# One fused kernel on one core: how the operations at the two ends of the attention stage are ordered on the five engines

**Profile.** The page is one execution under the profiler, slowest core; times in us unless marked ns, Lnnn a source line. Parts: engine busy times, 40 slices in busy tenths (PEclk is TensorE's granted clock), DMA queues, the critical chain, the costliest instruction groups (busy, mean ns, idle before and its releaser), DMA issues.

```text
span 1703.3 us, 27189 instructions
## 1 busy us (share of the span) xinstructions
PE 1633.5 (96%) x9318; PEld 1316.6 (77%) x9318; DVE 1162.8 (68%) x2767; ACT 989.0 (58%) x2329; POOL 403.7 (24%) x606
## 2 busy tenths in 40 slices
PE   6799998899999999999999799999999999999999
PEld 4588766667777777777776478878999999999998
DVE  7799865768787878777766448767565656565643
ACT  5688843777777777787877545534242424242432
POOL 5788620222222222222221102020202020101010
PEclk9899998989999999999999799999999999999999
DMA  7122233434444444444344515666746464646451
GB/s 306 60 82 82 86 124 77 129 71 129 99 127 100 126 100 125 103 122 110 95 97 112 198 51 204 247 223 246 257 158 252 161 248 169 247 173 248 173 198 68
DMA packets 61825, 254.78 MB, mean 150 GB/s; under 512 B 10581, under 2 KB 15957, under 8 KB 45945
## 3 DMA queue, kind: packets, MB, share of 16 engines
q1 hardware_dynamic: 61688, 253.06, 45.5%
HBM read 153.93 MB, written 48.23 MB: 119 GB/s over the span
## 4 chain that ended last, share of the span: by engine, by line
PE 85%; DVE 6%; DMA 3%; ACT 2%; issue 1%; SPq 1%; POOL 1%; DVEq 0%; POOLq 0%; ACTq 0%
PE psum L83 22%; PE psum L84 21%; PE psum L85 21%; PE psum L1928 5%; PE psum L1909 5%; PE psum L1956 5%; DMA k_raw<-in_w_in 1%; PE psum L1852 1%; DVE psum L1191 1%; PE psum L1860 1%; PE psum L3082 1%; DMA k_raw<-d 1%; PE psum L1842 0%; PE psum L1827 0%; DMA out<-k_result 0%
## 5 line engine op out<-in xcount | busy, mean ns | idle before, releaser
L1191 DVE CUSTOM_DVE_ANT_0 psum<-psum,b_mask 128x512 f32<-128x512 f32 (+3 forms) x512 | 242.9, 509 | 92.1 <-PE psum L1909 87.6
L1534 ACT ACTIVATE psum<-psum,b_mx 128x512 f32<-128x512 f32 (+3 forms) x512 | 258.0, 506 | 74.3 <-DVE b_mx L1191 71.9
L2991 ACT ACTIVATE k_act<-k_stack_f,k_smalls 128x512 f32<-128x512 f32 x112 | 81.0, 723 | 338.1 <-DVE k_stack_f L2779 338.1
L1544 ACT ACTIVATE k_exps<-psum 128x512 f32<-128x512 f32 (+1 forms) x384 | 196.4, 528 | 84.7 <-PE psum L1928 83.6
L1058 POOL TENSOR_SCALAR_AFFINE_SELECT k_exps<-k_exps 128x256 f32<-128x256 f32 x256 | 96.1, 412 | 458.8 <-ACT k_exps L1544 458.8
L2632 POOL TENSOR_SCALAR k_result<-k_result,k_pb 128x512 f32<-128x512 f32 x32 | 59.9, 1889 | 454.2 <-DVE k_result L2698 454.2
L2758 DVE TENSOR_TENSOR k_act_lo<-k_act,k_act_hi 128x512 fp32r<-128x512 f32 x112 | 77.3, 690 | 130.1 <-ACT k_act_hi L2994 130.1
L1928 PE MATMUL psum<-k_stack 98*128 98x512 f32 (+3 forms) x512 | 141.7, 340 | 12.6 <-ACT k_exps L1544 7.1
L83 PE MATMUL psum<-k_act_hi,k_w_hi 128*128 128x512 f32 x384 | 150.9, 393 | 0.6 <-DVE k_act_lo L2758 0.6
L84 PE MATMUL psum<-k_act_lo,k_w_hi 128*128 128x512 f32 x384 | 150.6, 392 | 0.0
L85 PE MATMUL psum<-k_act_hi,k_w_lo 128*128 128x512 f32 x384 | 150.3, 391 | 0.0
(11 more groups left out here) (377 smaller groups left out, 4445.3 us busy)
## 6 DMA issues: line engine op xcount, KB each, us to landing
k_stack<-w_factors SPq DMA_DIRECT2D x35, 1792.0 KB, 7.7
k_stack<-k_samples SPq DMA_DIRECT2D x384, 128.0 KB, 2.4
k_weights<-w_factors SPq DMA_DIRECT2D x17, 1792.0 KB, 7.7
x<-k_tokens SPq DMA_DIRECT2D x10, 1024.0 KB, 3.9
k_tokens<-x SPq DMA_DIRECT2D x8, 1024.0 KB, 5.2
d<-k_result SPq DMA_DIRECT2D x32, 256.0 KB, 2.9
k_raw<-x SPq DMA_DIRECT2D x8, 1024.0 KB, 4.9
k_raw<-d SPq DMA_DIRECT2D x8, 1024.0 KB, 7.1
```

The costliest lines, as they stand in the source:

```text
L1191: last = dve.tensor_tensor_reduce(got, got, mask[:, S - width:S], -INV_SQRT_DH, -2.0 * MASKED, ALU.add, ALU.min, mx[n % 2][:, h, t:t + 1])
L1534: act.activation(sc(n, u)[:, at:at + width], sc(n, u)[:, at:at + width], ACT.Exp, bias=mx[n % 2][:, h, t:t + 1], scale=-1.0, accum_out=sum ...
L1544: act.activation(exps[n % 2][:, h, at:at + width], by_key(n, u)[:, 0:width], ACT.Exp, scale=INV_SQRT_DH).then_inc(k_act, 1)
L2991: act.activation(act_f[:], whole_tile, ACT.Gelu, bias=small(smalls, "b1", 2 * pair % M + second)).then_inc(pair_gelu, 1)
```

**Old kernel.**

| what | value |
|---|---|
| median of 3 runs | 1706.26 us (1700.8 to 1706.82) |
| the profiled execution's own time | 1705.07 us |
| its span in the trace | 1703.3 us |
| mean granted TensorE clock | 0.976 |
| busy in the span: TensorE matmul | 1633.5 us (96%) |
| VectorE | 1162.8 us (68%) |
| ScalarE | 989.0 us (58%) |
| chain that ended last: TensorE's share | 85% |

**Task.**

```python
x = _L0_cond_ref(x, theta, phi)                       # rotate pairs of features
x = _L1_cond_ref(x, t, ...)                           # modulation, for each of 8 samples:
    # out = silu(scale * layer_norm(x) + shift) @ W_in + b_in
    # out = silu(scale * layer_norm(out) + shift) @ W_out + b_out;  x = out + x
x = _L2_cond_ref(x, safety_score, U, V, ...)          # steering:
    # basis = gram_schmidt(U) @ gram_schmidt(V).T
    # x = x + strength * (((x @ basis) @ basis.T[:, :R]) @ resp_w.T + ...)
x = _L3_cond_ref(x, gate_score, Wq, ...)              # a transformer block:
    # h = layernorm(x); Q, K, V = h @ Wq, h @ Wk, h @ Wv   (16 heads of 32)
    # attn = softmax(causal(Q K^T / sqrt(32)));  x1 = x + (attn @ V) @ Wo
    # x2 = x1 + gelu(layernorm(x1) @ W1) @ W2;  return x + g * (x2 - x)
```

**Modification.** The order of all five engines is written out as ten flat functions, a head and a tail for each engine. The head runs from the eleventh of the modulation's 16 blocks to the attention's group 3, and the tail from the attention's group 30 to the feed-forward's sixteenth first product. The modulation's loops now stop after its first five steps (`PREFIX`), and the generic loops with their hooks are gone; groups 4 to 29 (`STEADY`) keep their orders. The operations are the same ones in another order, with the PSUM buffers of the two ends claimed in an order of their own (`HEAD_USES`, `TAIL_USES`) and a few waits added where the order no longer implies them.

```diff
@@ modulation @@
+PREFIX = 5
@@ modulation, tensor @@
-        for n in range(2 * B):
+        for n in range(2 * PREFIX):
             st, b = SEQ[n]
             if n == AT[1, 0]:
                 pe.wait_ge(w_lo_set, 3)
             for at in range(2 * J):
-                half_tile(n, *((at // 2, at % 2) if n < 2 * B - 1 else (at % J, at // J)))
-                ahead(n, at)
+                half_tile(n, at // 2, at % 2)
+                if (n, at) == (3, 3):
+                    ahead()
                 for block_n, kind, when in STATS[n]:
                     if at == when:
                         (mean, variance)[kind](block_n)
+    def multiplied(eng, n):
+        eng.wait_ge(product, J * (n + 1))
+    def all_shifted(eng):
+        eng.wait_ge(shifted, 2 * 2 * B)
@@ attention @@
-USES = range(-G - 1, GROUPS + G)
-SLOTS = range(-1, GROUPS + G)
-STEPS = 12
+STEADY = range(G, GROUPS - 2)
 AFTER = B
+HEAD_USES = (
+    ("p", 0, 0), ("st", 0, 0), ("st", 0, 1), ("st", 0, 2), ("st", 0, 3), ("tin", 0, 0), ("tin", 0, 1), ("tin", 0, 2),
+    ("tin", 0, 3), ("tb", 0, 0), ("tb", 0, 1), ("tb", 0, 2), ("tb", 0, 3), ("q", 0, 0), ("k", 0, 0), ("pt", 1, 0),
+    ("v", 0, 0), ("v", 0, 1), ("p", 1, 0), ("q", 0, 1), ("k", 0, 1), ("st", 1, 0), ("st", 1, 1), ("st", 1, 2), ("st", 1, 3),
+    ("tin", 1, 0), ("q", 0, 2), ("k", 0, 2), ("tin", 1, 1), ("tin", 1, 2), ("tin", 1, 3), ("v", 0, 3), ("v", 0, 2),
+    ("q", 0, 3), ("k", 0, 3), ("tb", 1, 0), ("tb", 1, 1), ("tb", 1, 2), ("tb", 1, 3), ("q", 1, 0), ("k", 1, 0),
+    ("pt", 2, 0), ("p", 2, 0),
+)
+TAIL_USES = (
+    ("q", 7, 3), ("k", 7, 3), ("wo", 6, 0), ("wo", 6, 1), ("tin", 8, 0), ("tin", 8, 1), ("tin", 8, 2), ("tin", 8, 3),
+    ("wo", 6, 2), ("wo", 6, 3), ("tb", 8, 0), ("tb", 8, 1), ("tb", 8, 2), ("tb", 8, 3), ("wo", 7, 0), ("wo", 7, 1),
+    ("wo", 7, 2), ("wo", 7, 3),
+)
@@ attention, scalar @@
...
+            if n == 1:
+                act.wait_ge(steer_full, 6)
+            if n == 2:
+                act.wait_ge(modulation["var_full"], 2 * B)
...
+            if (n, u) == (0, 0):
+                modulation["multiplied"](act, 2 * B - 1)
...
@@ attention, tensor @@
-        def ahead(n, at):
-            if (n, at) == (3, 3):
-                steering(0)
-            if (n, at) == (11, 1):
-                gate_first(0)
-            if (n, at) == (12, 2):
-                gate_second(0)
-            if n == 13:
-                if at in (1, 3, 4, 5, 7):
-                    steering(1 + (1, 3, 4, 5, 7).index(at))
-                if at in (2, 6):
-                    if at == 2:
-                        modulation["freed"](pe, 42)
-                    p_first((at - 2) // 2)
-                    p_first((at - 2) // 2 + 1)
-            if n == 14:
-                if at in (1, 2):
-                    if at == 1:
-                        pe.wait_ge(steer_dve, 7)
-                        pe.wait_ge(row_made, 6)
-                    steer_piece(0, 2 * (at - 1))
-                    steer_piece(0, 2 * (at - 1) + 1)
-                if at == 7:
-                    tokens_in(0, 0)
-                    tokens_in(0, 1)
-            if n == 15:
-                if at == 1:
-                    tokens_in(0, 2)
-                    tokens_in(0, 3)
-                if at in (5, 6):
-                    tokens_back(0, 2 * (at - 5))
-                    tokens_back(0, 2 * (at - 5) + 1)
+        def ahead():
+            steering(0)
-        def slots(after):
-            for n in SLOTS:
-                if steady(n):
-                    groups[n % G](n, n // G)
-                    continue
-                for u in range(STEPS):
-                    if 0 <= n < GROUPS:
-                        score(n, u)
-                    if u not in AFTER_PIECES and 0 <= n - 1 < GROUPS:
-                        score_by_key(n - 1, u)
-                    if 0 <= n - 2 < GROUPS:
-                        if u == 4:
-                            context(n - 2, 0)
-                        if u == 5:
-                            context(n - 2, 1)
-                            context(n - 2, 3)
-                        if u == 6:
-                            context(n - 2, 2)
-                    if u == 8 and 0 <= n < GROUPS and not pieces_at_turn(n):
-                        maxima(n, 0)
-                    beside(n, u)
-                    if u == 2 and 0 <= n - 1 < GROUPS:
-                        maxima(n - 1, 1)
-                    if u in AFTER_PIECES and 0 <= n - 1 < GROUPS:
-                        score_by_key(n - 1, u)
-                    if u == 9 and n % G == 3 and present(n // G + 2):
-                        p_folded(n // G + 2)
-                    after(n, u)
-
-        return ahead, slots
+        def slots():
+            for n in STEADY:
+                groups[n % G](n, n // G)
+        return steps(ahead, gate_first, gate_second, steering, p_first, p_in_groups, p_folded, steer_piece, tokens_in, tokens_back,
+                     qk_piece, v_piece, wo_piece, score, score_by_key, maxima, context, output_bias, slots)
@@ written-out orders @@
+def tensor_head(mod, att):
...
+    mod.half_tile(12, 3, 1)
+    att.p_first(0)
+    att.p_first(1)
+    att.steering(1)
+    att.p_first(2)
+    att.p_first(3)
+    mod.half_tile(13, 0, 0)
+    att.steering(2)
+    mod.half_tile(13, 0, 1)
+    att.steering(3)
+    mod.half_tile(13, 1, 0)
+    mod.half_tile(13, 1, 1)
+    att.steering(4)
+    mod.half_tile(13, 2, 0)
+    mod.half_tile(13, 2, 1)
+    att.steering(5)
+    mod.half_tile(13, 3, 0)
+    mod.half_tile(13, 3, 1)
+    att.steer_piece(0, 0)
+    att.steer_piece(0, 1)
+    mod.half_tile(14, 0, 0)
+    mod.mean(15)
+    att.steer_piece(0, 2)
+    mod.half_tile(14, 0, 1)
+    att.steer_piece(0, 3)
+    mod.half_tile(14, 1, 0)
+    att.tokens_in(0, 0)
+    att.tokens_in(0, 1)
+    mod.variance(15)
+    mod.half_tile(14, 1, 1)
+    att.tokens_in(0, 2)
+    att.tokens_in(0, 3)
+    mod.half_tile(14, 2, 0)
+    mod.half_tile(14, 2, 1)
+    mod.half_tile(14, 3, 0)
+    mod.half_tile(14, 3, 1)
+    for k in range(3):
+        mod.half_tile(15, k, 0)
+    att.tokens_back(0, 0)
+    mod.half_tile(15, 3, 0)
+    att.tokens_back(0, 1)
+    att.tokens_back(0, 2)
+    mod.half_tile(15, 0, 1)
+    att.tokens_back(0, 3)
+    mod.half_tile(15, 1, 1)
+    for k in range(8):
+        att.qk_piece(0, 0, k)
+    mod.half_tile(15, 2, 1)
+    mod.half_tile(15, 3, 1)
+    att.p_in_groups(1)
+    att.v_piece(0, 0, 0)
+    att.v_piece(0, 0, 1)
+    att.gate_first(1)
+    att.v_piece(0, 0, 2)
+    att.v_piece(0, 0, 3)
+    att.score(0, 0)
+    att.score(0, 1)
+    att.gate_second(1)
+    for k in range(4):
+        att.v_piece(0, 1, k)
+    att.score(0, 2)
+    att.p_folded(1)
+    att.score(0, 3)
+    att.score(0, 4)
+    att.qk_piece(0, 1, 0)
+    att.qk_piece(0, 1, 1)
+    att.score(0, 5)
+    att.qk_piece(0, 1, 2)
+    att.qk_piece(0, 1, 3)
+    att.score(0, 6)
+    for k in range(4, 8):
+        att.qk_piece(0, 1, k)
+    att.maxima(0, 0)
+    att.score(0, 7)
+    att.score(0, 8)
+    att.output_bias()
+    att.steer_piece(1, 0)
+    att.steer_piece(1, 1)
+    att.score(0, 9)
+    att.steer_piece(1, 2)
+    att.steer_piece(1, 3)
+    att.score(0, 10)
+    att.score(0, 11)
...
+def tensor_tail(att, ff):
...
+    att.score(31, 8)
+    att.score_by_key(30, 4)
+    att.score(31, 9)
+    att.context(29, 0)
+    att.context(29, 1)
+    att.score_by_key(30, 5)
+    att.wo_piece(6, 15)
+    att.context(29, 3)
+    att.context(29, 2)
+    att.tokens_back(8, 0)
+    att.tokens_back(8, 1)
+    att.maxima(31, 0)
+    att.score_by_key(30, 6)
+    att.score_by_key(30, 7)
+    att.tokens_back(8, 2)
+    att.score(31, 10)
+    att.score(31, 11)
+    for k in range(8, 11):
+        att.score_by_key(30, k)
+    att.tokens_back(8, 3)
+    att.wo_piece(7, 0)
+    att.wo_piece(7, 1)
+    att.score_by_key(30, 11)
+    att.maxima(31, 1)
+    for k in range(3):
+        att.score_by_key(31, k)
+    att.context(30, 0)
+    att.context(30, 1)
+    att.context(30, 3)
+    att.score_by_key(31, 3)
+    att.context(30, 2)
+    for k in range(4, 8):
+        att.score_by_key(31, k)
+    ff.first_product(0)
+    att.score_by_key(31, 8)
+    att.score_by_key(31, 9)
+    att.wo_piece(7, 2)
+    att.score_by_key(31, 10)
+    att.score_by_key(31, 11)
+    ff.first_product(1)
+    att.context(31, 0)
+    att.context(31, 1)
+    att.context(31, 3)
+    att.context(31, 2)
+    ff.first_product(2)
+    for k in range(3, 16):
+        att.wo_piece(7, k)
+    ff.second_product(0, 0, 0, 1, 2, 3)
+    ff.first_product(3)
+    ff.second_product(1, 1, 0, 1, 2, 3)
+    ff.first_product(4)
+    ff.second_product(2, 2, 0, 1, 2, 3)
+    ff.first_product(5)
+    ff.first_product(6)
+    ff.second_product(3, 3, 0, 1, 2, 3)
+    ff.tokens(1, 0)
+    ff.second_product(4, 4, 0, 1, 2, 3)
+    ff.tokens(1, 1)
+    ff.tokens(1, 2)
...
+def vector_head(mod, att):
...
+    att.statistics(0, 0)
+    mod.shift(15, 0)
+    for k in range(1, 4):
+        att.statistics(0, k)
```

(457 more changed lines are left out.)

1435 lines of the change are left out of this document (779 added, 656 removed).

**Forecast.** TensorE, busy 96% of the span, was taken to bound the kernel. Idle time and withheld clock at the attention's two ends sum to 57 us; about 32 us was expected back: 1706 - 32 = 1674 us, range 1657 to 1700 us.

**Outcome.** The kernel now needs 2.4% less time.

| | before | after |
|---|---|---|
| median | 1705.95 us (1700.8 to 1706.82, 4 runs) | 1663.08 us (1660.57 to 1667.57, 4 runs) |
| ratio to before, 95% interval | | 0.9758 (0.9729 to 0.9786) |
| profiled execution: own time, span | 1705.07, 1703.3 us | 1660.57, 1658.8 us |
| mean granted TensorE clock | 0.976 | 0.987 |
| TensorE busy, matmuls | 1633.5 us, 9318 | 1609.5 us, 9318 |

The kernel is faster by 2.4%. First the profile page's line of busy times after the change (PE is TensorE, PEld its weight loads, DVE VectorE, ACT ScalarE, POOL GpSimd).

What follows compares the result with a forecast made beforehand.

Steps and rivals of the forecast that it cites:

- The gain can only come from TensorE's idle time and its clock: Whole kernel: matmuls stay the same, so only TensorE's idle time at the attention's two ends and clock lost there can yield.
- At the start of the attention (240 to 360 us) 16.6 us idle and 15.8 us of clock can be won, at its end (920 to 1000 us) 15.3 and 9.7 us: Attention's two ends: TensorE's idle time plus clock withheld while busy, together 57 us that could be won.
- Somewhat over half of these 57 us comes back, about 32 us: Both ends of the attention: expected gain of about 32 us out of 57 us, giving 1674 us.
- The clock recovers only where a gap closes: TensorE at both ends: given as the reason to expect about 32 us instead of the whole 57 us.
- The first sample's chain starts earlier, with the modulation's last half tiles spread into it: Attention's head: steering, statistics, normalised tokens and first scores stay serial but start earlier; no size of its own.
- At the end other work stands where TensorE waited: Attention's tail: wo pieces, contexts and the feed-forward's first products fill waits, among them 5.1 us for a load of maxima.
- One early operation could hold all behind it and make the kernel slower: In-order engines, such as first Q and K pieces: about 1718 us; chance 0.10 for slower by over 0.5%.

**Why the prediction was right.**

The written-out orders made the kernel 2.4% faster (1705.95 to 1663.08 us, ratio 0.9758, 0.9729 to 0.9786) because TensorE, which sets the time, hardly waits any more where the attention starts, and less where it ends. In the profiled executions, 44.5 us apart, it was idle for 20.5 us less, and the clock withheld some 17 us less from it. With the new order at the attention's start alone the kernel took 1673.5 us (31.0 us less than before), with the new order at its end alone 1693.5 us (11.1 us less). The sum, 42.1 us, is what the whole change brought (41.3 us by its ratio).

- *The gain can only come from TensorE's idle time and its clock.* Right, for all that the rows account for. Its 9318 matmuls are the same, and VectorE's busy time stayed (1162.8 and 1163.5 us). The idle time and the clock make some 37 of the 44.5 us; the other 7 us are shorter busy time that no row explains, and a second profile of the changed kernel has only about 1 us of it.
- *At the start of the attention (240 to 360 us) 16.6 us idle and 15.8 us of clock can be won, at its end (920 to 1000 us) 15.3 and 9.7 us.* Right at the start, where 31.0 of 32.4 us came back; at the end only 11.1 of 25.0 us did. At the start the idle time fell to 0.9 us, and what the clock withholds, by the same sum, to 3.2 us. At the end, from 880 to 1000 us after the change, 10.0 us idle and 6.6 us of clock are left. The 32.4 us are no strict bound, as TensorE was also idle for 2.2 us from 200 to 240 us and 0.9 us from 360 to 400 us.
- *Somewhat over half of these 57 us comes back, about 32 us.* This term was sized too low, and it hid two unlike shares: nearly all at the start, under half at the end. 41.3 us is 72%. The share was a guess that no row priced, so that the forecast of 1674 us came within 11 us of the measured time is in part luck.
- *The clock recovers only where a gap closes.* Right where gaps closed: at the start the granted clock rose from 0.88, 0.79 and 0.87 to 0.94, 0.98 and 1.00. But one fall is left there that no gap precedes: TensorE was busy throughout when the clock fell, within the output bias's 32 matmuls of one column each, which take 4.0 us.
- *The first sample's chain starts earlier, with the modulation's last half tiles spread into it.* Right, but it is the smaller part. The new order up to the first score alone brought 11.8 us, and the lead of 12.6 us that the first score had there was still 11.5 us at the end. The new order from the first score to the fourth group alone brought 12.8 us; some 6 us more came only with both.
- *At the end other work stands where TensorE waited.* Right: its wait for one load of maxima fell from 5.1 to 1.5 us. But a new wait of 5.0 us, for the low parts of the feed-forward's first activations, took part of it back. Two attempts to clear it by order failed: with ScalarE's factor copies moved behind the next gelu the kernel took 1663.91 us (0.977 of the kernel before), with VectorE's first result moved too 1665.91 us (0.9775), against 1664.87 us (0.9775) for the changed kernel itself. Each time the wait came back at another operation.
- *One early operation could hold all behind it and make the kernel slower.* This did not happen: although the first Q and K pieces stand ahead of the modulation's last half tiles, TensorE waited 0.8 us in all from 200 to 400 us. The one new gap at the start, 2.4 us from 160 to 200 us, did not lower the clock (1.00).

What stays open is what limits the start of the feed-forward. The loads of its factors are the candidate that the traces leave, but no run moved a load.

**What to carry to other kernels.**

Where one engine is always busy in the middle of a kernel, a lead won at the start is carried to the end unchanged, so each end's gap can be priced from its own rows (idle time, plus withheld clock times busy time) and tested alone. The price says what is there to win, not what an order wins: 31 of 32 us came back at the start here, 11 of 25 us at the end. An order by groups leaves gaps at the seam of two stages, where each holds work that fits the other's waits; writing the seam out operation by operation closed them at the start of the attention here. An earlier first operation is no gain by itself: of 21.1 us at the first score, 8.5 were work that had only been put behind it.

**What the runs showed of the hardware.**

The clock made some 17 of the 44.5 us. A gap costs again after it has ended: in the changed kernel TensorE was busy for 6.46 of the 10 us from 960 us, and in the next 10 us it was busy throughout with a granted clock of 0.77 (a mean of the levels 1.2 and 2.4 GHz).

```profile
960.00:970.00 10.00, 6.46 (x27) 5.01 (x26) 6.30 (x9) 2.96 (x6) 7.61 (x4) 0.89 0.87 300
970.00:980.00 10.00, 10.00 (x36) 7.99 (x35) 8.64 (x15) 4.69 (x8) 0.29 (x1) 0.77 0.55 214
```

The Trainium skill, on its page "TensorE: Matmul & The Clock Gate", section "Part 1: The HAM clock gate (the "warmup" mystery)", says that a hardware block sets the clock "based on how busy the PE has been recently". The two rows agree.

A fall need not follow a gap, though. At the start of the attention the changed kernel's TensorE was busy throughout from 200 to 270 us, and still the mean clock from 270 to 280 us was 0.75. It fell within the output bias, a block of 32 matmuls of one column each:

```profile
260.00:270.00 10.00, 10.00 (x47) 8.01 (x46) 7.54 (x23) 7.00 (x20) 0.00 (x0) 1.00 0.37 81
270.00:280.00 10.00, 9.98 (x52) 8.00 (x51) 7.55 (x21) 4.31 (x14) 0.00 (x0) 0.75 0.37 79
...
271.88 4.04 PE L1749 MATMUL psum<-k_smalls,k_wo_raw 128*128 128x1 f32 x32
```

In all nine traces behind this document the clock falls within this block, wherever the order puts it (it starts between 263.7 and 276.3 us), and stays at 1.2 GHz for 6.8 to 10.2 us. No run reshaped or split the block, so what that would give back is not shown.

Whether several short waits cost less clock than one long one these runs do not show either. With ScalarE's copies moved, the longest wait in the feed-forward's first part was 2.4 us (6.8 us in all), and the clock from 960 to 1000 us was 0.96; with one wait of 3.5 us (5.0 us in all with the other) it was 0.91. But from 920 to 960 us it was 0.87 against 0.91, so over both slices the clock withheld about the same, 6.2 and 6.6 us.
